# Shorter loading block with late weight splits, a first head group in halves, an inverse root of eleven steps and shorter fills in a one-core decoder layer

### What is the reference?

```python
x = x + mamba(layernorm(x))             # in_proj 256->1288, conv of 4 taps, scan in chunks, gate, rms norm, out_proj
x = x + cross(layernorm(x), ctx, mask)  # Wq, Wk, Wv (1024 x 256), Wo; 16 heads of 64
y = layernorm(x)
y = y + attention(rmsnorm(y, g1))       # causal, 16 query heads of 16 on 4 key heads, rotary
y = y + moe(rmsnorm(y, g2))             # 4 experts of hidden 768, the best 2 of them
x = x + y
```

### Which lines change?

1. Loading: the block brings and splits only `win`, in two column blocks. SP waits for the nine small transfers of ACT, then issues the transfers of the eight other weights without waiting for them. Their raw copies lie where the low copies will be, and the subtraction is in place.
2. In the first group's Mamba stage ACT and DVE split wout, wv, wq and wk in seven pieces of up to 1024 columns, between the tiles; DVE also scales wout there, and POOL makes the diagonal tile `dd`. In the first group's cross stage ACT and POOL split wo (two pieces), aqkv, awo and gate.
3. The inverse root has one short first step with fitted constants and one last step of four instructions: eleven instructions instead of thirteen, with two of the waits fewer.
4. In attention (every group) the first head group is turned, copied and masked in two halves of 256 tokens (one sequence each), the first half before the last tile is split; keys are split ahead of queries; the copy of the values goes behind the rotation. Fills of 24 and 7 matmuls become 8 and 6.
5. The normalisation of the next group's x moves from before the head loop into its rounds n = 8 to 16, a piece in each.

The diff, cut to its core:

```diff
 def inverse_root_of(dve, ch, out, tmp):
-    hv, t = tmp
-    ch.then(dve.tensor_scalar(hv, t, -0.5, None, ALU.mult))
-    ch.link(dve.tensor_scalar(out.bitcast(I32), t.bitcast(I32), 1, None, ALU.logical_shift_right))
-    ch.link(dve.tensor_scalar(out.bitcast(I32), out.bitcast(I32), -1.0, float(0x5F3759DF), ALU.mult, ALU.add))
-    for _ in range(3):
-        ch.link(dve.tensor_tensor(t, out, out, ALU.mult))
-        ch.link(dve.tensor_tensor(t, t, hv, ALU.mult))
-        ch.link(dve.scalar_tensor_tensor(out=out, in0=t, scalar=1.5, in1=out, op0=ALU.add, op1=ALU.mult))
+    root_seed(dve, ch, out, tmp)
+    root_first(dve, ch, out, tmp)
+    root_last(dve, ch, out, tmp)
...
+def load_weights(nc, ctx, I, W, RAWS, K, XN, ps, stored):
...
         def _(sp):
             sp.dma_start(XN[:], I["x"][0]).then_inc(s["x_in"], 16)
-            for n, src in raws:
-                sp.dma_start(raw[n][:], src).then_inc(loaded[n], 16)
+            sp.dma_start(raw[:, :, CONV], I["win"][:, :, CONV]).then_inc(s["win_conv_in"], 16)
+            sp.dma_start(raw[:, :, GATE], I["win"][:, :, GATE]).then_inc(s["win_gate_in"], 16)
+            sp.wait_ge(s["small_in"], 144)
+            for n in LATE:
+                sp.dma_start(RAWS[n][:], I[n]).then_inc(s[f"{n}_in"], 16)
...
+def stage_mamba(nc, ctx, g, I, W, RAWS, K, XN, XG, CX, ps, s, w, last):
...
+                for i in range(2 * t, min(2 * t + 2, len(SPLIT))):
+                    split_high(i)
...
+                        if g == 0:
+                            dve.wait_ge(w["wout_in"], 16)
+                            dve.tensor_tensor(RAWS["wout"][:], RAWS["wout"][:],
+                                              K["nw"][:].unsqueeze(2).to_broadcast([P, XT, D]),
+                                              ALU.mult).then_inc(w["wout_scaled"], 1)
...
                 if i >= 1:
                     mid(i - 1)
+                    for j in range(2 * (i - 1), min(2 * i, len(SPLIT))):
+                        split_low(j)
...
+def stage_cross(nc, ctx, g, W, RAWS, K, XG, CX, KL, ps, s, w, last):
...
+                if n % 4 == 3 and n // 4 < len(SPLIT):
+                    i = n // 4
+                    name, k = SPLIT[i]
+                    act.wait_ge(w[f"{name}_in"], 16)
+                    act.activation(piece_of(W[name][0], name, k, SIZE[name]), piece_of(RAWS[name], name, k, SIZE[name]),
+                                   ACT.Copy).then_inc(w["cross_high"], 1)
...
-            keep_busy(pe, OB[1], K, 24)
-            pe.wait_ge(s["qk_low"], 2 * GT)
...
-            for i in range(3):
-                build(i)
-            keep_busy(pe, TB[0], K, 7)
+            keep_busy(pe, OB[1], K, 8)
+            turn_first(0)
+            repeat_first(0)
+            pe.wait_ge(s["v_copied"], 1)
+            keep_busy(pe, BB, K, 6)
+            turn_first(1)
             scores(0)
+            repeat_first(1)
             scores(1)
...
+            split(0)
+            split(1)
+            split(2)
+            copy_k(0)
+            mask_first(0, 0)
+            place_first_kv(0)
+            split(3)
+            place_first_q(0)
+            mask_first(0, 1)
+            copy_k(1)
+            place_first_q(1)
+            place_first_kv(1)
+            mask_first(1, 0)
+            mask_first(1, 1)
...
-            dve.wait_ge(s["next_x_in"], 16)
-            normed(dve, ch, xr, XN, st, mvn, rstn, nt, s["next_normed"])
...
             for n in range(NHD + 3):
                 if n < NHD:
                     masked(n)
+                if NORM <= n < NORM + GT + 5:
+                    next_norm(n - NORM)
```

More of the change, by code:

```diff
@@ L329, in stage_mamba @@
         HH = NH // 2
+        SIZE = {n: W[n][0].shape[1] * W[n][0].shape[2] for n in LATE}
+        SPLIT = pieces(IN_MAMBA, SIZE) if g == 0 else []
         block = own.enter_context(nc.Block())
@@ L522, in masks, with split_high @@
                 ins.then_inc(s["decays_masked"], 1)
+            def split_high(i):
+                n, k = SPLIT[i]
+                act.wait_ge(*((w["wout_scaled"], 1) if n == "wout" else (w[f"{n}_in"], 16)))
+                act.activation(piece_of(W[n][0], n, k, SIZE[n]), piece_of(RAWS[n], n, k, SIZE[n]),
+                               ACT.Copy).then_inc(w["mamba_high"], 1)
             masks(0)
@@ L710, in stage_cross @@
         RB = (*S3, O2[0])
+        SIZE = {n: W[n][0].shape[1] * W[n][0].shape[2] for n in LATE}
+        SPLIT = pieces([n for n in LATE if n not in IN_MAMBA], SIZE) if g == 0 else []
         block = own.enter_context(nc.Block())
@@ L1322, in _, with split @@
                 part_high(act, uh[:, k, :], TB[k][:], K["g1"][:, k:k + 1]).then_inc(s["y_high"], 1)
-            for t in range(GT):
+            def split(t):
                 act.wait_ge(s["qk_rotated"], t + 1)
@@ L1343, in built @@
                         act.wait_ge(s["scores_ready"], PER * (m - 1))
[L1344 removed]
+                    ins = act.activation(kv[:, m % 2, what - 1, :], BB[:], ACT.Copy)
                 ins.then_inc(s["built_placed"], 1)
[L1347 to L1350 removed]
+            split(0)
[12 more added lines that the diff above has]
+            mask_first(1, 1)
             for n in range(NHD + 1):
@@ L1462, in normalise, with next_norm @@
                                   o.unsqueeze(3).to_broadcast([P, 2, QT, AD]), ALU.mult).then_inc(s["heads_normalised"], 1)
-            dve.wait_ge(s["next_x_in"], 16)
-            normed(dve, ch, xr, XN, st, mvn, rstn, nt, s["next_normed"])
+            def next_norm(step):
+                if step < GT:
+                    if step == 0:
+                        dve.wait_ge(s["next_x_in"], 16)
+                    moments(dve, ch, XN[:, step, :], st[:, step, :], mvn[:, step, :])
+                elif step == GT:
+                    ch.sync()
+                    ch.link(dve.tensor_scalar(nt[:, 2], mvn[:, :, 1], LN_EPS, None, ALU.add))
+                    root_seed(dve, ch, rstn[:], tmp)
+                elif step == GT + 1:
+                    root_first(dve, ch, rstn[:], tmp)
+                elif step == GT + 2:
+                    root_last(dve, ch, rstn[:], tmp)
+                else:
+                    for t in range((step - GT - 3) * 2, (step - GT - 2) * 2):
+                        dve.tensor_scalar(xr[:, t, :], XN[:, t, :], mvn[:, t, 0:1], rstn[:, t:t + 1],
+                                          ALU.subtract, ALU.mult).then_inc(s["next_normed"], 1)
             for n in range(NHD + 3):
```

284 lines of the change are left out of this document (172 added, 112 removed).

### Where does the old version spend its time?

The page is one execution under the profiler, slowest core; times in us unless marked ns, Lnnn a source line. Parts: engine busy times, 40 slices in busy tenths (PEclk is TensorE's granted clock), DMA queues, the critical chain, the costliest instruction groups (busy, mean ns, idle before and its releaser), DMA issues. The chain is left out here.

```text
span 1441.1 us, 25407 instructions
## 1 busy us (share of the span) xinstructions
PE 1269.0 (88%) x8500; PEld 1123.7 (78%) x8500; DVE 959.7 (67%) x2994; ACT 675.8 (47%) x1498; POOL 263.5 (18%) x267
## 2 busy tenths in 40 slices
PE   0888999989799998988999988899996159999997
PEld 0577997967699897778988966799795148888886
DVE  5675767676577766766767676576766965555553
ACT  4535644745366274625635654465374213333331
POOL 3100004310000160100005210000341513333332
PEclk9999999999999999999999999999998559999999
DMA  5005510010263001006500010452701002222221
GB/s 211 30 1 124 133 38 16 2 59 1 61 149 86 15 2 47 13 1 149 138 22 1 2 59 1 98 138 60 275 4 32 0 15 37 38 38 38 38 37 23
DMA packets 45261, 80.39 MB, mean 56 GB/s; under 512 B 8432, under 2 KB 18160, under 8 KB 44496
## 3 DMA queue, kind: packets, MB, share of 16 engines
q1 hardware_dynamic: 36976, 69.19, 17.8%
q0 software_dynamic: 6720, 9.18, 3.9%
q10 hardware_dynamic: 1440, 0.39, 0.1%
HBM read 28.01 MB, written 8.78 MB: 26 GB/s over the span
## 5 line engine op out<-in xcount | busy, mean ns | idle before, releaser
L955 ACT ACTIVATE b_pp<-b_pp,b_nm 128x256 f32<-128x256 f32 x256 | 116.0, 501 | 86.8 <-DVE b_nm L993 85.9
L833 PEld LDWEIGHTS bank<-b_va,b_pt 128*128 128x128 f32 x1024 | 127.6, 191 | 4.0
L833 PE MATMUL bank<-b_va,b_pt 128*128 128x65 f32 x1024 | 128.5, 269 | 0.0
L174 PE MATMUL bank<-identr 128*128 128x512 f32 x378 | 101.0, 419 | 27.0 <-PEq L300 12.0
L174 PEld LDWEIGHTS bank<-identr 128*128 128x128 f32 x378 | 74.0, 201 | 44.0 <-issue 20.2
L1246 PE MATMUL bank<-c_v,c_pt 128*128 128x68 f32 x768 | 101.1, 268 | 0.1
L1179 POOL TENSOR_SCALAR c_qv<-c_rot,const 128x512 fp32r<-128x512 f32 x56 | 87.2, 1574 | 68.9 <-ACT c_rot L1340 68.9
L1246 PEld LDWEIGHTS bank<-c_v,c_pt 128*128 128x128 f32 x768 | 97.6, 191 | 1.7 <-DVE c_pt L1451 0.7
L993 DVE CUSTOM_DVE_ANT_0 b_pp<-bank,mask 128x256 f32<-128x256 f32 x256 | 97.0, 417 | 0.0
L100 PE MATMUL bank<-e_up_low,e_xh 128*128 x210 | 89.9, 428 | 1.5 <-DVE e_xl L185 1.4
L1224 PE MATMUL bank<-c_kv,c_qv 128*128 128x128 f32 (+1 forms) x512 | 88.4, 298 | 2.7 <-ACT c_kv L1344 2.7
(11 more groups left out here) (374 smaller groups left out, 3632.6 us busy)
## 6 DMA issues: line engine op xcount, KB each, us to landing
b_kst<-b_kh SPq DMA_DIRECT2D x128, 128.0 KB, 2.3
k_low_twice<-b_kl SPq DMA_DIRECT2D x128, 128.0 KB, 2.4
b_qst<-b_ql SPq DMA_DIRECT2D x64, 128.0 KB, 2.3
raw_up<-in_w SPq DMA_DIRECT2D x4, 768.0 KB, 10.0
raw_down<-in_w SPq DMA_DIRECT2D x4, 768.0 KB, 12.0
XN<-in_x SPq DMA_DIRECT2D x5, 512.0 KB, 3.5
context<-in_ctxT SPq DMA_DIRECT2D x4, 512.0 KB, 5.3
mask<-in_mask SPq DMA_DIRECT2D x4, 512.0 KB, 6.0
```

The lines of the kernel that those rows point to most:

```text
L174: pe.matmul(bank[:].rearrange("p (a b) -> p a b", b=P), K["identr"][:], K["identr"][:].unsqueeze(1).to_broadcast([P, GN // P, P]), start=T ...
L833: ins = pe.matmul(O2[u % 2][:, at:at + VW], pt[:, n % 2, kt * S + qt * P:kt * S + (qt + 1) * P], va[:, b * QT + kt, 2 * j + hp, :], start= ...
L955: act.activation(pp[:, n % 3, qt, :], pp[:, n % 3, qt, :], ACT.Exp, bias=nm[:, n % 4, qt:qt + 1], scale=-1.0).then_inc(s["probs_exp"], 1)
```

### How fast was the old version?

| | us |
|---|---|
| median of 3 runs (lowest to highest) | 1443.42 (1442.49 to 1443.8) |
| the profiled execution | 1442.89 |
| its span | 1441.1 |
| PE busy | 1269.0 (88%) |
| DVE busy | 959.7 (67%) |
| ACT busy | 675.8 (47%) |
| POOL busy | 263.5 (18%) |
| granted TensorE clock, mean | 0.961 |

### What was predicted before the run?

PE, busy 88% of the span, was taken as the bound, leaving only its idle or fill time to gain. Terms -21.4 + 2.7 + 0.5 - 6.6 - 11.2 + 3.2 = -32.8 gave 1410 us, range 1402 to 1420.

### Faster or slower?

Change in run time: -2.3%.

| | before | after |
|---|---|---|
| time, median | 1443.61 us (4 runs, 1442.49 to 1444.08) | 1410.72 us (4 runs, 1410.26 to 1411.84) |
| profiled execution | 1442.89 us, span 1441.1 | 1411.18 us, span 1409.3 |

The ratio is 0.9774, with an interval of 0.9757 to 0.9791: 33 us less. The forecast was 1410 within 1402 to 1420.

The account below looks back on a forecast made before the run.

Parts of the forecast that it names:

- Loading, -21.4: Loading, once: with only win split there, Mamba starts at 16.3 and not at 37.7, -21.4 us.
- Rival 1: Loading: small transfers stay slow (22.6), so Mamba starts near 25.8 instead of 16.3; 1419.5 us, chance 0.09.
- Pieces in the first Mamba stage, +2.7: First Mamba stage: seven weight pieces queue on ACT and DVE, root starts at 96.8 not 94.08; +2.7, ends +1.1 to +8.4.
- Pieces in the first cross stage, +0.5: First cross stage: five weight pieces fall into ACT's idle time; +0.5 us, ends 0 and +4.
- The root, -6.6: Mamba, attention start, twice at attention end: shorter root saves 0.41 each, in four groups, -6.6 us; none in cross.
- First head group in halves, -11.2: Start of attention, four times: first exponential 3.0 behind 501.53 instead of 5.8, -2.8 per stage, -11.2 us.
- The next group's x in the loop, +3.2: Head loop, four times: 6.0 us of DVE rows in nine rounds, mostly covered by waits; 0.8 per stage, +3.2 us.
- End of attention, -3.3: End of attention: two shorter roots per group, 0.8 less from first root to the border; -2.5 and -0.8 us.
- Rival 2: Start of attention: the TensorE clock falls, costing 8 to 12 us over four stages; 1418 to 1422 us, chance 0.09.
- Rival 4: Slower than before: clock falls at attention's start and stays low in the head loop, +38 per stage, 1560; chance 0.02.
- Rival 3: Head loop: DVE becomes the bound in rounds 8 to 16, 5.2 more per stage, 1431 us; chance 0.04.
- Rival 5: Both ends of attention: PE's fills are last, so roots and halves don't shorten the path; 1410 + 3.3 to + 6.6; chance 0.06.

Follow-up runs that it names:

- experiment 7: Changed kernel, but SP no longer waits for the nine small transfers before issuing the eight bulk weights; 1416.66 us (single run).
- Experiment 8: Changed kernel with the low parts of six split pieces moved to the end of the first Mamba stage; 1417.53 us (single run).
- experiment 6: Changed kernel with the attention stage of before (first head group in one piece, next x ahead of the loop), new root kept; 1420.09 us.
- Experiment 12: Changed kernel with next-x steps spread over rounds 2 to 17, fills in Mamba and cross, and value copy ahead of the rotation's last sum; 1401.26 us.
- experiment 1: Changed kernel with the steps on the next group's x starting in round 2 of the head loop instead of round 8; 1411.08 us.
- experiment 10: Changed kernel with the steps on the next group's x spread over rounds 2 to 17, seed in halves, no fills added; 1409.84 us.
- experiment 4: The changed kernel a second time, nothing edited, for a second trace; 1410.78 us.
- Experiment 3: Changed kernel with fills added in PE's Mamba idle stretches (16 or 5 before the last convolution wait, 11 behind the last output projection); 1410.43 us.

### Where the prediction was right, and where it was not

- *Loading, -21.4: right* (-21.8). Both assumptions under it held: the small transfers landed early, and only because SP holds the bulk back (experiment 7). Rival 1 fell, but its mechanism is real. Its price was 7.2 and not 9.5. (The 22.6 in it is POOL's idle time read as an instant; that wait ended at 23.06.)
- *Pieces in the first Mamba stage, +2.7: right in kind, too large.* Experiment 8 gives 1.5 at the root. The step that failed is the last tile's chain: I had it 1.65 late, but measured from the first matmul its first row is not late at all (69.18 against 91.15 less the 21.82 of loading, 69.33), since DVE's wait for PE ahead of it took the pieces in, and PE was 0.8 ahead, since fewer of its first products ran at the low clock. M to V in group 0 is then -0.4 for the root, +1.5 for the pieces, -0.8 for this clock (an estimate; the root starts 56.30 behind the first matmul before the change and 55.46 in experiment 8), and about +1.1 because the fills at the cross stage's start (80.43) ran at the low clock: +1.4, as measured.
- *Pieces in the first cross stage, +0.5: within its ends, and nothing measurable.* V to A grew by 0.19, as in the groups without pieces (0.20 and 0.24).
- *The root, -6.6: right at three of the four places*, 0.38 each at the end of attention and 0.39 at its start, 0.16 of that ahead of A. In Mamba no run separates it from the clock.
- *First head group in halves, -11.2: near, by a sum of two errors.* From the stage's start to the first exponential are 20.32 and not 23.2, where 20.0 was forecast. A to E gave -10.9 with its share of the root, and experiment 6 puts 2.46 per stage, 9.8 in all, on the new start. Experiment 12 shows 0.85 more that the moved value copy costs. That edit stood in the diff, and I gave it no price: DVE's sum fell beside POOL's subtraction. Without it the halves would be worth 3.3, more than my 2.8.
- *The next group's x in the loop, +3.2: the mis-sized term.* It measured +6.3. I took the rows' time (6.0) against DVE's mean wait (4.9), with the root's pieces at 1.4. The moments were free, as I said. But the seed took 2.0 us in one round instead of 0.7, ahead of a copy that PE waits for. The forecast weighed the contention with POOL for the four large normalisations, and not for the small rows of the root, which are tensor_scalar rows too.
- *The clock: right at one place, wrong in the argument.* Rival 2 asked whether the clock falls at the start of attention. It does not. But I argued from one row, 2.33 at 1.00 behind 3.01 us of standing, as if that row were a rule. Behind the same 3.00 the fills ran at the low clock after the change (80.43). One trace shows one outcome of such a stretch, not the rule. Rival 4 was argued from a row misread: the clock was not back within the fills behind 60.35 but at 66.05, 5.7 us after they began. The sum needed a term of 0 for the clock, with ends of some 3 us on both sides.
- *End of attention, -3.3:* 0.5 to 0.8 per border, where 0.8 was forecast; the last part gave 2.5 more, where the clock is low for about 7 us less.
- *Rivals 3, 4 and 5* did not come. The loop grew by 1.6 per stage, not 5.2; the clock was 1.00 all through it; and the roots shortened the path by their whole length at both ends of attention, so fills were not last there.

So the number was right because +3.1 in the loop, +1.9 at the start of attention and +2.2 in the cross stages stood against -2.9 in Mamba of groups 1 to 3, -2.5 at the end and -0.8 elsewhere. The mechanisms of the large terms were right; that the total came out within 1 us is luck, since these terms missed by 2 to 3 us each.

### What carries over to other kernels?

When small DVE rows are moved into a loop, look at what POOL does in that round, row by row, and not only at DVE's mean idle time; a seed of four rows on four numbers can cost as much as a large tile. Price every moved line of a diff, a copy of 0.21 us as well: it decides who starts first. And before a difference of 2 or 3 us is put down to an edit, cut both traces into stages and read the granted clock of each: here edits worth 3 to 5 us in the stage they touched left the total within 1 us (experiments 1 and 10), and their traces have more low clock in other stages.

### What did the runs show of the hardware?

- DVE and POOL hold each other up on some rows that read SBUF on both, tiny ones too. DVE's tensor_scalar rows on 4 elements took 0.37 to 0.64 beside POOL's masks and 0.17 without. Not every row pays: the shift among them (L144) took 0.17 beside the masks as well, and the moments' rows 0.42 and 0.18 with and without them. A sum of 128x320 took 0.48, 0.73 or 1.00, by where it stood to POOL's subtraction. The Trainium skill, SBUF — State Buffer, section "SBUF: two separate sides", says that the port pair which the two share is an exclusive lock, taken by whoever starts first for its whole instruction. Experiment 12 agrees with the first half (the later one pays, DVE 1.00 or POOL 1.04). The second half doesn't fit the masks: these take 1.57 each, and three DVE rows waited 0.33 to 0.47 within 2 us, the last of them started at 500.86, behind the start of a mask at 500.77, and ended at 501.48, 0.86 ahead of that mask's end.
- The granted clock behind an idle stretch of PE of 1.7 to 3.0 us is not a property of the program. With the same waits it fell in one execution and not in the other (experiment 4). Some 8 us of low clock between V and A cost 1.8 to 2.0 us (119.14 and 119.19 against 117.2 to 117.3), and 3.4 us more of it in Mamba 1.2 (M to V 64.6 to 64.8 in experiment 10 against 63.4). The Trainium skill, TensorE: Matmul & The Clock Gate, Part 1, says that the low clock is the default and activity releases it. Experiment 3 agrees in the first Mamba stage, where idle time was filled. In Mamba of groups 1 to 3 of the same run PE did not stand idle ahead of the fall, and the clock fell all the same.
